# Causal masks as products on TensorE, and a first attention pipelined by key tile

## The diff under test

The mask is added to the score's diagonal block in PSUM by two bf16 products per head (a 64-row selection matrix times a 64-row block of the mask), each head on its own half of the array's rows. VectorE then takes one plain, negated maximum over both heads. Keys and queries are transposed pair by pair ("tkq"), keys copied by VectorE and queries by ScalarE. The order is by tile: tile r of the scores is followed by tile r - 10 of the transposed scores, with the second transposition ("tsq") at the second tile of the next pair. The idle weights of the events change with it.

```diff
+LAG = 10
-    for g in range(NG + 1):
-        rounds(g if g < NG else None, g - 1 if g else None)
-        if g + 1 < NG:
-            add(0.5, "tk", b, g + 1)
-            add(0.5, "tq", b, g + 1)
-        if g < NG:
-            add(1.0, "tsq", b, g)
-        if g:
-            add(0.8, "pv", b, g - 1)
-            add(1.0, "to", b, g - 1)
+    add(0.3, "tkq", b, 1)
+    for r in range(NP * TJ + LAG):
+        p, u = divmod(r, TJ)
+        if r >= LAG and (r - LAG) % (2 * TJ) == 0 and r > LAG:
+            add(0.8, "pv", b, (r - LAG) // (2 * TJ) - 1)
+        if p < NP:
+            add(0.8, "s", b, p, u)
+        if u == TJ - 1 and p < NP:
+            add(0, "aux", b, p)
+        if r >= LAG:
+            add(0.8, "st", b, *divmod(r - LAG, TJ))
+        if r >= LAG and (r - LAG) % (2 * TJ) == 1 and r > LAG + 1:
+            add(0.3, "to", b, (r - LAG) // (2 * TJ) - 1)
+        if u == 1 and 1 <= p <= NP:
+            add(0.3, "tsq", b, p - 1)
+        if u == 1 and 2 <= p + 1 < NP:
+            add(0.3, "tkq", b, p + 1)
+    add(0.8, "pv", b, NG - 1)
+    add(1.0, "to", b, NG - 1)
...
-        causal = sb("causal", [P, T], BF16)
+
+        pick = sb("pick", [P, 2, P], BF16)
+        future = sb("future", [P, 2, P], BF16)
...
-                    for h in range(2):
-                        scores = ps[:, bank + h, 0:P * (u + 1)]
-                        dve.tensor_tensor_reduce(scores, scores, causal[:, P * (TJ - 1 - u):T], 1.0, NEG, ALU.add, ALU.max,
-                                                 peak[:, p % 2, u, h:h + 1]).then_inc(l_vector, 1)
+                elif kind == "s":
+                    b, p, u = e[1:]
+                    bank = bank_of(e)
+                    dve.wait_ge(l_psum, value(PE, e, 1))
+                    dve.tensor_reduce(negm[:, p % 2, u], ps[:, bank:bank + 2, 0:P * (u + 1)], X, ALU.max,
+                                      negate=True).then_inc(l_vector, 1)
...
-                elif kind in ("tk", "tq", "tsq"):
-                    b, g = e[1:]
-                    to = {"tk": keys[:, (2 * g) % 4], "tq": q1[:, 0], "tsq": q2[:, 0]}[kind]
-                    act.wait_ge(l_psum, value(PE, e, 1))
-                    act.activation(to, ps[:, bank_of(e)], ACT.Copy).then_inc(l_scalar, 1)
+                elif kind == "tkq":
+                    b, p = e[1:]
+                    act.wait_ge(l_psum, value(PE, e, 2))
+                    act.activation(q1[:, p % 2], ps[:, bank_of(e) + 1], ACT.Copy).then_inc(l_scalar, 1)
+                elif kind == "tsq":
+                    b, p = e[1:]
+                    act.wait_ge(l_psum, value(PE, e))
+                    act.activation(q2[:, p % 2], ps[:, bank_of(e)], ACT.Copy).then_inc(l_scalar, 1)
...
+                elif kind == "s":
+                    b, p, u = e[1:]
+                    bank = bank_of(e)
+                    free(e)
+                    if u == 0:
+                        pe.wait_ge(l_vector, value(VE, ("tkq", b, p)))
+                        pe.wait_ge(l_scalar, value(SC, ("tkq", b, p)))
+                    for h in range(2):
+                        rows = slice(HS * h, HS * (h + 1))
+                        pe.matmul(ps[:, bank + h, 0:P * (u + 1)], q1[rows, p % 2, P * u:P * (u + 1)],
+                                  keys[rows, p % 4, 0:P * (u + 1)], start=True, stop=False)
+                    if b == 0 and p == 0 and u == 0:
+                        pe.wait_ge(halves, 4)
+                        pe.wait_ge(halves_copied, 32)
                     for i in range(2):
...
                         for h in range(2):
                             rows = slice(HS * h, HS * (h + 1))
...
+                            mm = pe.matmul(ps[:, bank + h, P * u:P * (u + 1)], pick[rows, i], future[rows, i],
+                                           start=False, stop=i == 1)
+                    mm.then_inc(l_psum, 1)
```

More of the change, by code:

```diff
@@ L61, in add @@
         ev.append((idle, event))
[L63 to L68, removed]
     add(2.5, "turn", b, 0)
@@ L140, in first_events @@
              ("v", 0): [("wsplit", 2)],
[L141 to L144, removed]
+             ("tkq", 0, 0): [("tern", 1)],
+             ("tkq", 0, 1): [("wsplit", 3), ("wsplit", 4)],
+             ("s", 0, 1, 0): [("abs", 2)],
+             ("s", 0, 2, 0): [("tern", 2)],
              ("x2", 0): [("ering",)]}
@@ L240, in value @@
     return (EXPERT_AT if e[0] in EXPERT else LAYER_AT)[e][engine] + n
-READ = {"tern": (0, 1), "turn": (2, 2), "qk": (4, 4), "v": (2, 0), "tk": (1, 1), "tq": (1, 1), "tsq": (1, 1), "pv": (1, 0), "to": (0, 2),
+READ = {"tern": (0, 1), "turn": (2, 2), "qk": (4, 4), "v": (2, 0), "tkq": (1, 1), "tsq": (1, 0), "s": (0, 1), "st": (1, 0), "pv": (1, 0), "to": (0, 2),
         "tz": (2, 2), "wo": (0, 2), "up": (1, 2), "qk1": (2, 2), "v1": (2, 2), "s1": (2, 4), "tp": (2, 2),
@@ L249, in slots @@
 def slots():
-    slot, held = {}, {}
-    had = {}
+    slot, held, had = {}, {}, {}
     n = 0
@@ L255, in slots @@
         kind = e[0]
-        if kind in EXPERT or not (kind in READ or kind in ("sst", "down", "tl")):
+        if kind not in READ and kind not in ("down", "tl"):
             continue
[L258 to L271, removed]
+        accumulating = ("down", e[1], 0) if len(e) > 1 else None
+        alone = kind in ("tern", "cb") or e[1] == 0 and kind not in ("logits", "tl", "tp2")
+        ways = 4 if alone else 2
+        if kind == "down" and e[2] > 0:
+            slot[e] = slot[accumulating]
             continue
-        for part in ("s", "t") if kind == "sst" else ("",):
-            if part and e[2 if part == "s" else 3] is None:
-                continue
+        n += 1
+        if kind in ("up", "cb") and n % ways == slot.get(("down", 0, 0) if kind == "cb" else accumulating):
             n += 1
[L277 to L284, removed]
+        slot[e] = n % ways
+        held[e] = had.get(slot[e])
+        had[slot[e]] = e
     return slot, held
@@ L381, in program @@
         rstd = sb("rstd", [P, 2, TJ])
-        peak = sb("peak", [P, 2, TJ, 2])
+        negm = sb("negm", [P, 2, TJ, 2])
         zinv = sb("zinv", [P, TJ, 4])
@@ L404, in program @@
         consts = sem("consts")
+        halves = sem("halves")
+        halves_copied = sem("halves_copied")
         x_loaded = sem("x_loaded")
@@ L414, in program @@
         stored = sem("stored")
-        N_CONSTS = 10
+        N_CONSTS = 9
         loads = [t["wqkv0"], t["wo0"], t["wqkv1"], t["wo1"], t["gate_w"], t["w_up"], t["w_gate"], t["w_down"]]
@@ L441, in half, with bank_of @@
             return slice(HALF * g, HALF * (g + 1))
-        def bank_of(e, part=""):
-            return 2 * (SLOT[e] if e[0] == "down" else SLOT[e, part])
+        def bank_of(e):
+            return 2 * SLOT[e]
         def to_xt(b, n):
@@ L506, in _ @@
                     sp.dma_start(gb[:], t["gate_b"].to_broadcast([P, NE])).then_inc(bias_loaded, 16)
+                    sp.wait_ge(halves, 4)
+                    for m in (pick, future):
+                        sp.dma_start(m[HS:P], m[0:HS]).then_inc(halves_copied, 16)
                 elif kind == "wsplit" and e[1] == 1:
@@ L579, in _ @@
             pool.memset(ident[:], 0.0).then_inc(const_zero, 1)
-            pool.memset(causal[:], 0.0).then_inc(const_zero, 1)
+            pool.memset(pick[0:HS], 0.0).then_inc(const_zero, 1)
+            pool.memset(future[0:HS], 0.0).then_inc(const_zero, 1)
             pool.memset(epsc[:], EPS).then_inc(consts, 1)
             pool.memset(halfc[:], -0.5).then_inc(consts, 1)
-            pool.wait_ge(const_zero, 2)
+            pool.wait_ge(const_zero, 3)
             pool.affine_select(out=ident[:], in_=ident[:], compare_op=ALU.not_equal, fill=1.0, base=0,
                                pattern=[[-1, P]], channel_multiplier=1).then_inc(consts, 1)
-            pool.affine_select(out=causal[:, T - P:T], in_=causal[:, T - P:T], compare_op=ALU.is_ge, fill=NEG, base=0,
-                               pattern=[[-1, P]], channel_multiplier=1).then_inc(consts, 1)
+            for i in range(2):
+                pool.affine_select(out=pick[0:HS, i], in_=pick[0:HS, i], compare_op=ALU.not_equal, fill=1.0, base=HS * i,
+                                   pattern=[[-1, P]], channel_multiplier=1).then_inc(halves, 1)
+                pool.affine_select(out=future[0:HS, i], in_=future[0:HS, i], compare_op=ALU.is_ge, fill=NEG, base=HS * i,
+                                   pattern=[[-1, P]], channel_multiplier=1).then_inc(halves, 1)
             pool.wait_ge(consts, 2)
@@ L611, in _ @@
                         pool.memset(top4[:, :, TOP_K:8], NEG).then_inc(consts, 1)
-                elif kind == "sst" and e[3] is not None:
-                    b, _, p, u = e[1:]
+                elif kind == "st":
+                    b, p, u = e[1:]
                     causal_block = pairs_pt(p, u)[:, :, 0:P]
@@ L778, in _ @@
                                           qkt[:, j, NH:2 * NH, 0:HD].bitcast(F32), ALU.subtract).then_inc(l_vector, 1)
```

(103 more changed lines are left out.)

9 lines of the change are left out of this document (2 added, 7 removed), and 1 row of the table kind.

## The program it belongs to

```python
def _L0_attn_ref(x, Wq, Wk, Wv, Wo):
    NH = 16
    B, T, D = x.shape            # 4, 512, 256
    hd = D // NH
    q = (x @ Wq.T).reshape(B, T, NH, hd).transpose(0, 2, 1, 3)
    k = (x @ Wk.T).reshape(B, T, NH, hd).transpose(0, 2, 1, 3)
    v = (x @ Wv.T).reshape(B, T, NH, hd).transpose(0, 2, 1, 3)
    att = jnp.einsum('bhtd,bhsd->bhts', q, k) / jnp.sqrt(jnp.asarray(hd, x.dtype))
    neg = jnp.finfo(att.dtype).min
    mask = jnp.triu(jnp.full((T, T), neg, dtype=att.dtype), k=1)
    att = att + mask
    w = jax.nn.softmax(att, axis=-1)
    z = jnp.einsum('bhts,bhsd->bhtd', w, v)
    z = z.transpose(0, 2, 1, 3).reshape(B, T, D)
    return z @ Wo.T
...
    x = x + _L0_attn_ref(_layernorm(x, axis=-1), ...)
    x = x + _L0_ffn_ref(_layernorm(x, axis=-1), ...)   # ternary weights, 256 -> 1024 -> 256
    x = x + _L1_attn_ref(_layernorm(x, axis=-1), ...)  # one head of 256 channels
    x = x + _L1_ffn_ref(_layernorm(x, axis=-1), ...)   # 16 experts of 176, top 4, and a shared one
    return x
```

## Where the time went without the edit

| | |
|---|---|
| Time, median of 3 runs | 1105.02 us (1101.45 to 1107.82) |
| The profiled execution: time, span | 1103.37 us, 1101.6 us |
| TensorE matmul busy | 919.4 us (83%) |
| VectorE busy | 559.4 us (51%) |
| ScalarE busy | 441.6 us (40%) |
| GpSimd busy | 442.2 us (40%) |
| Granted TensorE clock, mean | 0.932 of full speed |

### One profiled run, no edit

How to read it: one execution, slowest core, us unless ns; L and a number is a source line. 1 busy time by engine, 2 the same in 40 slices (tenths; PEclk the granted TensorE clock), 3 DMA queues, 4 the chain that set the end, 5 groups by cost and what they waited for, 6 DMA issues and landing times.

```text
span 1101.6 us, 15246 instructions
## 1 busy us (share of the span) xinstructions
PE 919.4 (83%) x5444; PEld 727.3 (66%) x5444; DVE 559.4 (51%) x1409; ACT 441.6 (40%) x764; POOL 442.2 (40%) x496
## 2 busy tenths in 40 slices
PE   5487877788888778898898897979888987979996
PEld 4353666566655667776666676967666776967885
DVE  5964545475552543556555454566555354553332
ACT  5334222354545333343445333433444432423442
POOL 3412331055666454422334445032333344044564
PEclk9677889799989898999999999989999998999998
DMA  6000010154445313326334322124333322138773
GB/s 215 1 1 1 20 29 1 58 180 148 154 158 170 112 54 105 115 72 195 103 112 130 134 77 85 60 68 140 124 112 119 123 75 76 62 92 268 243 248 119
DMA packets 55115, 120.04 MB, mean 109 GB/s; under 512 B 5568, under 2 KB 14400, under 8 KB 55040
## 3 DMA queue, kind: packets, MB, share of 16 engines
q1 hardware_dynamic: 55040, 119.06, 33.6%
HBM read 96.63 MB, written 22.41 MB: 108 GB/s over the span
## 4 chain that ended last, share of the span: by engine, by line
PE 58%; DVE 16%; POOL 14%; ACT 6%; issue 3%; DMA 2%; POOLq 0%; DVEq 0%; SPq 0%; ACTq 0%
PE ps L1353 15%; PE ps L1101 11%; PE ps L1367 9%; PE ps L1110 5%; PE ps L1237 5%; DVE ps L790 4%; POOL ys L658 4%; POOL rx L665 4%; PE ps L1199 4%; PE ps L1300 2%; DVE rx L910 2%; ACT pt L998 2%; DMA w<-w_split 2%; PE ps L1247 2%; PE ps L1174 2%
## 5 line engine op out<-in xcount | busy, mean ns | idle before, releaser
L1353 PE MATMUL ps<-xe,w 128*128 128x512 f32 x1152 | 312.6, 412 | 26.7 <-POOL w L626 15.3
L1353 PEld LDWEIGHTS ps<-xe,w 128*128 128x128 f32 x1152 | 212.0, 194 | 80.9 <-POOL w L626 17.7
L1367 PE MATMUL ps<-w,ys 128*128 128x256 f32 x1152 | 164.8, 294 | 37.8 <-POOL w L631 16.1
L1367 PEld LDWEIGHTS ps<-w,ys 128*128 128x128 f32 x1152 | 151.9, 198 | 50.9 <-issue 20.6
L658 POOL TENSOR_TENSOR ys<-rx,ys 128x512 fp32r<-128x512 f32 x96 | 123.2, 1284 | 154.3 <-ACT ys L1072 154.3
L790 DVE CUSTOM_DVE_ANT_0 ps<-ps,causal 128x128 f32<-128x128 f32 (+3 forms) x256 | 119.6, 516 | 53.5 <-PE ps L1174 49.5
L910 DVE SCALAR_TENSOR_TENSOR rx<-tx,rx 128x512 f32<-128x512 f32 x88 | 65.9, 749 | 133.3 <-POOL rx L665 130.6
L998 ACT ACTIVATE pt<-ps 128x1024 f32<-128x1024 f32 (+3 forms) x128 | 88.5, 707 | 99.4 <-PE ps L1185 99.1
L616 POOL TENSOR_SCALAR_AFFINE_SELECT pt<-pt 128x256 f32<-128x256 f32 x128 | 57.6, 454 | 174.6 <-ACT pt L998 173.7
L665 POOL TENSOR_TENSOR rx<-gx,routing 128x512 f32<-128x512 f32 x88 | 113.3, 1288 | 28.0 <-POOL ys L658 13.5
L1072 ACT ACTIVATE ys<-rx 128x512 fp32r<-128x512 f32 x96 | 60.2, 627 | 92.2 <-DVE rx L910 86.3
(11 more groups left out here) (153 smaller groups left out, 1297.5 us busy)
## 6 DMA issues: line engine op xcount, KB each, us to landing
w<-w_split SPq DMA_DIRECT2D x72, 512.0 KB, 4.4
routing<-routing_kept SPq DMA_DIRECT2D x88, 256.0 KB
w<-w_split SPq DMA_DIRECT2D x72, 256.0 KB, 4.0
w_split<-w SPq DMA_DIRECT2D x24, 512.0 KB, 4.1
raw<-w_in SPq DMA_DIRECT2D x24, 256.0 KB, 3.3
w_split<-w SPq DMA_DIRECT2D x24, 256.0 KB, 3.3
raw<-w_in SPq DMA_DIRECT2D x24, 128.0 KB, 3.1
xin<-x_in SPq DMA_DIRECT2D x4, 512.0 KB, 3.7
```

The costliest lines, as they stand in the source:

```text
L1353: mm = pe.matmul(ps[:, (U_BANK, G_BANK)[k]], w13[:, n % R13, 4 * l + 2 * k + kh], xe[:, b % 2, q, kh], start=i == 0, stop=i == len(terms) - 1)
L1367: mm = pe.matmul(by_tokens(SUM_BANK + j // 2)[:, j % 2], ys[:, n % 2, l, P * j:P * (j + 1)], w2[:, n % R2, q], start=c == 0 and i == 0 and ...
```

## On the chip

The edit saved 4.1% of the run time.

| | before | after |
|---|---|---|
| Time, median | 1105.55 us (1101.45 to 1107.82, 4 runs) | 1059.22 us (1055.25 to 1063.08, 4 runs) |
| Ratio | | 0.9585, 95% interval 0.9539 to 0.9631 |
| Span of the profiled execution | 1101.6 us | 1053.5 us |
| TensorE matmul busy | 919.4 us | 918.0 us |
| VectorE busy | 559.4 us | 526.8 us |

The kernel is 46 us faster, four times the forecast 11 us and outside the range. TensorE executes 512 more matmuls and is busy as long as before. What went is its idle time: 1101.6 - 919.4 = 182.2 us before, 1053.5 - 918.0 = 135.5 us after. That its busy time did not rise goes with a higher granted clock: 0.951 to 0.954 in the four executions of the kernel after, and 0.924 to 0.940 in the 21 of the kernel before whose clock is on record. The profiled execution after is the fastest of its four, so the spans differ by 48.1 us and the medians by 46.3.

A forecast was written before the change was run, and what follows sets the result against it. TensorE was taken to bound the stages where attention is interleaved with expert products, VectorE the first sequence's attention at first. The terms -8 - 23 - 4 + 24 gave -11 us, so 1094 us, range 1073 to 1116.

The forecast's parts named there:

- A lighter VectorE and a longer lag give 8 us in the first sequence: First sequence's attention, where VectorE sets the pace at first: about 1 us less per head pair, eight pairs, 8 us with the lag.
- The maximum was estimated at 3.0 us for a pair: VectorE's maximum for one head pair's four tiles: 3.7 us before, 3.0 us as one plain maximum over both heads.
- TensorE's waits on the maxima go in the other three sequences, 23 us: Other three sequences: 24 us of waits and perhaps 4 more; most go as the queries' turn leaves its maximum, 23 us.
- The masks add 31 us, of which 24 on the bound stages: 512 added mask products on TensorE at 0.06 us each: 31 us, 24 where TensorE is the bound.
- The strongest way named to the other side: Masks cost about 0.12 us each, 46 us on the bound stages; waits give back only their present cost; 1117 us.
- A lighter VectorE and a denser TensorE give 4 us more: A further gain, no place named, from less work on VectorE and fewer gaps on TensorE: perhaps 4 us.

## Looking back

### Why the prediction was right about the direction and wrong about the size

The main cause of the 46 us is the order of TensorE's work in the three interleaved attentions. With the new order and the old mask the kernel took 1063.1 us against 1100.9 us, 37.7 us less; with the new mask and the old order 1095.0 us, 5.9 us less.

- **A lighter VectorE and a longer lag give 8 us in the first sequence.** Right in size, half right in the reason: that stage fell by 10.2 us (92.5 to 82.3), and the mask and the plain maximum alone gave 7.3 us of it. VectorE was nearly always busy in the first third (30.3 of 32 us), but over the stage TensorE was as busy (61.9 us against 60.3). Only 4.1 us of the gain are TensorE's idle time. The other 6.1 us are its busy time, 61.9 to 55.7 us with 128 more products, at a granted clock of 0.86 against 0.73 of full speed (the levels are 2.4 GHz and half of that). With the mask products left out of the new kernel the stage took 85.3 us at a clock of 0.76. The prediction had no term for this. No share of the longer lag shows: with six tiles in place of ten the kernel took 1060.3 us. The maximum was estimated at 3.0 us for a pair and measured at 3.2. The Trainium skill, "VectorE: DVE Perf Modes", section "The perf-mode tier table", gives a reduction one element per cycle at best whatever it reads; by that no change of type would have made it faster, and no run here tried one.
- **TensorE's waits on the maxima go in the other three sequences, 23 us.** The size was nearly right: in their attentions these waits went from 25.2 to 4.8 us, 20.4 us less. The reason given, that the second transposition stood right behind its own maximum, was wrong. In the kernel before, 13.0 of 18.0 us of such waits in front of transpositions stood before the next keys and queries, which do not read that maximum. Put back behind the last maximum of every second pair, with single tiles as events, the transpositions cost nothing clear (1060.2 us against 1059.2 on another chip). What TensorE waits for is the PSUM slot: with two slots in turn, the event after next needs the slot of a score tile, and so the end of its maximum. How much TensorE work stands between them decides. With all bursts of expert products moved out from between a score tile and its neighbour, and nothing else, 12.7 us came back, and 13.7 us of waits for the maximum.
- **The masks add 31 us, of which 24 on the bound stages.** This term failed. Without the 512 products the kernel took 1050.3 us, so they cost 8.9 us (6.3 by its ratio to the kernel before), 0.017 us each, not 0.06. In the profiles the three interleaved attentions get 9.0 us longer by them and TensorE is busy 11.6 us more there, still half of 24 or less. The estimate took its upper end from a pair of f32 products at their full pipelined length (0.33 us), which isn't what one costs in a row of them. Two f32 weight loads of 64 rows take 0.19 us in the timeline, four bf16 ones 0.11 us; the median load is 183 ns long in f32 and 96 ns in bf16. The Trainium skill, "TensorE: Matmul & The Clock Gate", section "Weight-path perf modes", says that loads of 128 weights that aren't f32 go by a fast path; the trace agrees, 96 ns against 183. The strongest way named to the other side, 46 us for the masks on the bound stages, was five times the 8.9 us that all of them cost (and -8 - 23 - 4 + 46 is 11, so 1116 us and not 1117).
- **Missing in the sum: the work that is handed on, and the waits that name no maximum.** The new idle weights give the attention of each sequence 2 or 3 bursts fewer, 7 in all, some 12 us of TensorE's work, and the stages that take them in got only 1.9 us longer: they had idle time to fill. With only this weight set in the kernel before, the time fell by 15 us while the waits for the maximum stayed. The diff showed these weights, and the prediction did not price them. It also counted only wait rows that name the maximum, and 15.3 of the 35.7 us of idle time that went in the three attentions name something else, expert weights and their DMA above all.
- **A lighter VectorE and a denser TensorE give 4 us more.** Where both kernels have the new order and no mask products, the plain maximum in place of the masked one gave 12.8 us. That looks like the forecast's 8 and 4, but 8.6 us of it are waits for the maximum (18.3 to 9.7 us over the whole span), which the forecast had counted among its 23: its terms overlap, and no run shows this one alone. The masks took most of the 12.8 us back (1063.1 us with the old mask in the new order, 1059.2 with the new one).

In the sum, then, for the three interleaved attentions: the forecast was -23 - 4 + 24 = -3 us, and they fell by 37.8 us. Waits for the maximum gave 20.4 us of that, other waits 15.3, and TensorE's busy time fell by 2.1 where 24 us more were forecast: the masks put 11.6 us in, and the 7 bursts took about as much out. What is left of the 2.1 us isn't traced; the granted clock in these stages rose too (0.94, 0.98 and 0.97 to 0.96, 0.99 and 1.00).

Two parts of the order are shown one at a time, the place of the bursts (12.7 us) and their share (15 us, in which a changed place of the remaining bursts is contained). They were measured from opposite ends, one taken out of the new kernel and one put into the old, and need not add. If they do, some 10 us of the order's 37.7 stay with its other parts: pair-wise transpositions, the copies split over the engines, the output's transposition standing off from its product (that wait fell from 6.5 to 1.0 us). None of these was tried alone.

### What to carry to other kernels

Where one engine is fed from two streams in a fixed order, look at what stands between a tile and the next user of its buffer slot: the same work placed there or one event later was worth 12.7 us here. Price a weight or a constant that steers the interleaving like any other part of a diff, since it acts in every stage (15 us here): work moved into a stage with idle time can cost less than it frees. Price a short added matmul by the interval between loads in a row of them, not by the length of one, and check the idle list for waits that name other engines before taking a wait's name for its cause.

### What the runs showed of the hardware that was not expected

- Four bf16 weight loads of 64 rows and 128 columns pass in 0.11 to 0.12 us on TensorE, two f32 ones in 0.19 us, and 512 mask products with their loads cost 8.9 us of time, though the profile lists them at 0.23 us each.
- TensorE's matmul busy time is not a sum of work: it was 919.4 us before and 918.0 us after with 512 more matmuls, while leaving those out took 12.5 us off it and 8.9 us off the time. Four kernels with the same 5444 matmuls were busy 919.4, 915.0, 911.0 and 905.5 us, at mean granted clocks of 0.932, 0.932, 0.941 and 0.947.
- Short added products went with a higher granted clock. In the first sequence's attention it was 0.80 to 0.86 in the five profiled kernels with mask products and 0.70 to 0.76 in the four without, and there the kernel with them was the faster one by 3.0 us (82.3 against 85.3, one profiled execution each). The runs do not show why.
